# Small products reordered on two shared PSUM banks, and fewer, larger broadcast transfers, in a fused attention and mixing kernel

## The chip, the cores and the metric

One core of a Trainium2 chip runs the whole kernel. The metric is the time of one execution on the device in microseconds (us). The engines are TensorE (PE, matmuls, with PEld for its weight loads), VectorE (DVE), ScalarE (ACT), GpSimd (POOL) and SyncE (SP), which here only issues transfers; 16 DMA engines carry them. Each engine works through its own instructions in order, and semaphores tie the engines together.

## The reference

The input is 8 batches of 512 tokens of 128 values, all in float32. What is computed, cut to its core:

```python
def attn(tokens):                         # b, n = 8, 512; H = 8 key heads, QH = 16 query heads, DH = 64
    x = rmsnorm(tokens, norm_w)
    q = heads(x @ Wq); k, v = heads(x @ Wkv)
    q = l2norm(q) * (q_gamma + 1) * sqrt(DH)
    k = l2norm(k) * (k_gamma + 1) * sqrt(DH)
    sim = tanh(q @ k.T / 50) * 50 * DH ** -0.5     # two query heads to a key head
    a = softmax(where(causal, -max, sim))
    return merge(a @ v) @ Wout

def ffn(x):
    return real(ifft(fft(x) @ (w_real + 1j * w_imag))) + bias

x = x + layernorm(attn(layernorm(x)))
x = x + layernorm(ffn(layernorm(x)))
```

## The kernel before

**Tiles and loops.** The outer loop runs over the batches b = 0 to 7. Within it, i = 0 to 3 runs over pairs of key heads; each pair has two units g = 0, 1 (one query head of each key head), so that a batch has 8 units. The kernel is a software pipeline written out by hand, one `iteration` function for each engine. While the attention of batch b runs, the projections of batch b + 1 (`project`, `project_values`, flag `prep`), the output side of batch b - 1 (`post`) and the last layernorms of batch b - 2 (`late`) are worked in.

**One step i on PE.** Scores of the pair (`scores`, L379), values of the units one pair back (`values`, L397), projections of pair i of the next batch (L336), the softmax denominators of the previous pair (`denominators`, L418), and at the end of the step something else: values' projections at i = 0 and 2 (L344); `sum_squares(nb, 0)` (L356) and `out_project` (L428) at i = 1; `sum_squares(nb, 1)`, `x1_transpose` (L436) and `token_transpose(b + 2)` (L323) at i = 3.

**Two shared banks.** All of PE's small products (projections, denominators "den", sums of squares "ssq", output projection "op", transposes "xT" and "x1T", "mix") write one of two PSUM banks. `bank_sequence` lists the uses in PE's order, and they take the banks alternately. A use waits until the use before it on the same bank has been copied out (`vacant`), by DVE for "den" and "ssq", by ACT for the others.

**Norms.** Each query and key needs 1/norm. ACT squares the raw projections (`squares`), PE sums the squares of two pairs (`sum_squares`, group 0 for pairs 0 and 1, group 1 for 2 and 3), DVE takes the inverse root in a chain of 13 small instructions (`inverse_norms`, L905 to L919), SP stores the result to DRAM (`store_norms`, L265, four transfers) and spreads each row over 64 partitions (`spread_norms`, L276, six transfers of 128 KB a pair), and DVE multiplies (`normalize`, L929, L931), after which the pair's scores can run.

**Denominators.** DVE adds up the probabilities of a unit (`sums`, L944 to L949) once POOL has masked them (L780), PE sums over partitions (L418), DVE inverts (`invert`, L955), SP stores (L249) and spreads (`spread_den`, L254, four transfers of 128 KB), and DVE weighs the accumulated values (`weigh`: og, L974, one for each g; then oT, L980). The values of a unit (L397) wait until the og of the unit that had the same accumulator is done.

**Orders that the change touches.** On DVE, step i begins with `weigh` (of pair i - 2; at i = 0 and 1 of the batch before, pairs 2 and 3), then `inverse_norms(b, 1)` at i = 0 or `inverse_norms(nb, 0)` at i = 2, then `sums` of the last unit, `normalize`, `invert` of the pair before, `sums` of the first unit. On SP the order of an iteration is: residual and token loads, `store_norms(b, 1)`, `spread_norms(b, 2)`, `spread_den(b - 1, 3)`, `spread_norms(b, 3)`, `spread_den(b, 0)`, `store_norms(b + 1, 0)`, `spread_norms(b + 1, 0)`, `spread_den(b, 1)`, `spread_norms(b + 1, 1)`, the output store, `spread_den(b, 2)`. `spread_den` waits for `invert`, stores, waits for the store's landing, and spreads.

## Time and profile before

| | us |
|---|---|
| median of 3 runs (lowest to highest) | 655.64 (654.46 to 656.15) |
| profiled execution, whole | 656.39 |
| profiled execution, its span | 654.4 |
| PE busy | 570.9 |
| ACT busy | 444.0 |
| DVE busy | 428.9 |
| POOL busy | 219.1 |

The profile covers the span; 2.0 us of the execution's time lie around it. Busy times are sums over the span. A matmul's end is modelled, so a busy PE is not PE at its best rate. The granted clock of the profile is that of TensorE: 1.00 is 2.4 GHz and 0.50 is 1.2 GHz; its mean here is 0.952. In a timeline row the figures are start, duration, engine, line of the kernel, operation, what it writes and reads, count, and in brackets the idle time before it and what ended that. A wait is put down to what came last.

### The profile page before, as it was taken

The page shows a single profiled execution, that of the slowest core. Times are in us where ns is not written, and L with a number is a line of the kernel's source. Part 1 is how long each engine was busy: PE and PEld are TensorE (multiplying, and loading weights), DVE is VectorE, ACT ScalarE, POOL GpSimd, SP SyncE. Part 2 cuts the span into 40 slices and gives each one's busy share as a digit, 9 for nine tenths or more (in the row PEclk, how much of TensorE's full clock was granted, in tenths as well). Part 3 has the DMA queues.
Part 4 walks back from the last instruction along what each step waited for, and adds up shares of the span by engine and source line. Part 5 has one row for each costly group of instructions (what it writes and reads, how often), then busy time and mean ns, then how long its engine had stood idle before and what let it go on. Part 6 is the DMA issues. An engine that isn't in the chain of part 4 may idle for free.

```text
span 654.4 us, 12294 instructions
## 1 busy us (share of the span) xinstructions
PE 570.9 (87%) x4591; PEld 308.3 (47%) x4591; DVE 428.9 (66%) x1002; ACT 444.0 (68%) x516; POOL 219.1 (33%) x381
## 2 busy tenths in 40 slices
PE   6789887999699986999879987999869998688794
PEld 4345433464344633464435634456434644345363
DVE  2365745776766876578756776568755686756756
ACT  3678765868578674868758775786848686565630
POOL 2215212244323541254413532234412243223413
PEclk9899988999989997999989999899979998899898
DMA  4123122313222142412332142122423122231111
GB/s 149 39 93 117 58 84 80 121 37 124 64 72 85 50 135 70 118 53 68 105 97 86 39 141 62 55 85 62 122 53 122 50 71 84 70 114 38 53 53 33
DMA packets 46004, 52.58 MB, mean 80 GB/s; under 512 B 7025, under 2 KB 25338, under 8 KB 45946
## 3 DMA queue, kind: packets, MB, share of 16 engines
q1 hardware_dynamic: 45946, 51.81, 26.1%
q8 instruction: 36, 0.59, 0.4%
q14 instruction: 22, 0.18, 0.1%
HBM read 47.26 MB, written 4.52 MB: 79 GB/s over the span
## 4 chain that ended last, share of the span: by engine, by line
PE 37%; DMA 20%; DVE 18%; SPq 10%; ACT 6%; issue 5%; POOL 3%; DVEq 0%; POOLq 0%; ACTq 0%
DMA spread<-den_rows 12%; PE score L379 11%; PE acc L397 9%; PE bank L336 6%; DMA den_rows<-rden 6%; SPq L276 4%; SPq L254 4%; ACT prob L663 3%; POOL prob L780 2%; ACT prob L656 2%; DVE og L974 2%; PE bank L418 2%; DVE raw L931 2%; DVE rden L955 2%; PE bank L344 2%
## 5 line engine op out<-in xcount | busy, mean ns | idle before, releaser
L780 POOL TENSOR_SCALAR_AFFINE_SELECT prob<-prob 128x256 f32<-128x256 f32 x256 | 138.5, 574 | 361.1 <-ACT prob L663 361.0
L656 ACT ACTIVATE prob<-score 128x768 f32<-128x768 f32 (+1 forms) x192 | 161.4, 880 | 61.8 <-PE score L379 59.8
L379 PE MATMUL score<-raw 64*128 64x512 f32 (+3 forms) x1024 | 175.1, 473 | 2.2 <-ACT prob L656 1.3
L397 PE MATMUL acc<-prob,vs 128*64 128x512 f32 (+3 forms) x1024 | 158.4, 453 | 19.4 <-DVE og L974 19.4
L663 ACT ACTIVATE prob<-prob 128x1792 f32<-128x1792 f32 (+1 forms) x128 | 155.5, 1268 | 0.0
L397 PEld LDWEIGHTS acc<-prob,vs 128*64 128x64 f32 x1024 | 69.8, 141 | 116.5 <-issue 76.2
L379 PEld LDWEIGHTS score<-raw 64*128 64x128 f32 x1024 | 90.1, 196 | 54.9 <-issue 40.4
L944 DVE TENSOR_TENSOR p_sum<-prob 128x768 f32<-128x768 f32 x64 | 69.2, 1081 | 63.1 <-POOL prob L780 62.8
L974 DVE TENSOR_TENSOR og<-acc,spread 128x512 f32<-128x512 f32 x64 | 43.7, 688 | 87.9 <-DMA spread<-den_rows 86.7
L336 PE MATMUL bank<-xT,w_c 128*128 128x512 f32 x192 | 95.2, 626 | 1.8 <-ACT raw L611 1.8
L611 ACT COPY raw<-bank 128x512 f32<-128x512 f32 x96 | 56.0, 586 | 26.1 <-PE bank L336 25.6
L336 PEld LDWEIGHTS bank<-xT,w_c 128*128 128x128 f32 x192 | 31.1, 189 | 62.8 <-issue 37.0
L947 DVE TENSOR_TENSOR p_sum<-p_sum,prob 128x512 f32<-128x512 f32 x64 | 44.6, 697 | 18.9 <-POOL prob L780 18.5
L621 ACT ACTIVATE sq<-raw 128x1536 f32<-128x1536 f32 x32 | 47.3, 1478 | 0.3
L931 DVE SCALAR_TENSOR_TENSOR raw<-raw,gain,scale 128x512 f32<-128x512 f32 x64 | 45.5, 752 | 0.0
L955 DVE RECIPROCAL rden<-bank 128x128 f32<-128x128 f32 x32 | 30.5, 952 | 11.4 <-PE bank L418 11.1
L753 POOL TENSOR_TENSOR ln<-ln,minus_half 128x4 f32<-128x4 f32 x29 | 36.3, 1251 | 2.4
L323 PE MATMUL bank<-ident,xin 128*128 128x128 f32 x32 | 7.1, 360 | 29.5 <-DVE ssg L905 29.5
L344 PE MATMUL bank<-w_c,xT 128*128 128x512 f32 x64 | 31.7, 618 | 0.9 <-ACT vs L627 0.9
L602 ACT COPY xT<-bank 128x512 f32<-128x512 f32 x8 | 4.7, 585 | 40.5 <-PE bank L323 40.5
L751 POOL TENSOR_SCALAR ln<-ln 128x4 f32<-128x4 f32 x29 | 9.9, 342 | 59.7 <-DVE ln L883 58.6
L949 DVE TENSOR_TENSOR p_sum<-p_sum,prob 128x256 f32<-128x256 f32 x64 | 27.3, 426 | 2.2
(113 smaller groups left out, 499.1 us busy)
## 6 DMA issues: line engine op xcount, KB each, us to landing
scale<-rn_rows SPq DMA_DIRECT2D x192, 128.0 KB, 2.9
spread<-den_rows SPq DMA_DIRECT2D x124, 128.0 KB, 3.2
xin<-in_L_attn_tokens_dram SPq DMA_DIRECT2D x8, 256.0 KB, 2.8
xres<-in_L_attn_tokens_dram SPq DMA_DIRECT2D x8, 256.0 KB, 3.9
den_rows<-rden SPq DMA_DIRECT2D x31, 64.0 KB, 1.6
out_dram<-res SPq DMA_DIRECT2D x7, 256.0 KB, 3.1
rn_rows<-rn SPq DMA_DIRECT2D x64, 6.0 KB
prob<-in_L_attn_Wkv_dram SPq DMA_DIRECT2D x2, 256.0 KB, 3.4
```

Of the source, the lines that this page charges most:

```text
L336: pe.matmul(bank_of(*use)[:], w_c[:, (3 * i + k) * P:(3 * i + k + 1) * P], xT[:], start=True, stop=True).then_inc(written(*use)[0], 1)
L344: pe.matmul(bank_of("v", m, t)[:], xT[:, t * P:(t + 1) * P], w_c[:, QK:], start=True, stop=True)\
L379: mm = pe.matmul(s[:, h, at:at + N - j * P], kq[rows, 0, j * P:(j + 1) * P], kq[rows, 1 + g, j * P:N], start=True, stop=True)
L397: mm = pe.matmul(acc[h * DH:(h + 1) * DH, g, j * P:N], vs[j][b % V_BUFS][:, head * DH:(head + 1) * DH], prob[q % P_BUFS][:, P_AT[j][h]:P_A ...
L611: act.copy(raw[n % RAW_BUFS][:, k, :], bank_of("pj", m, i, k)[:]).then_inc(copied("pj", m, i, k)[0], 1)
L621: act.activation(sq[i % 2][:], raw[n % RAW_BUFS][:], ACT.Square).then_inc(sq_done, 1)
L656: act.activation(prob[q % P_BUFS][:, at:at + 2 * w].rearrange("p (g n) -> p g n", g=2), score[(UNITS * k + u) % 2][:, :, 0:w], ACT.Tanh).t ...
L663: act.activation(prob[q % P_BUFS][:, part], prob[q % P_BUFS][:, part], ACT.Exp, scale=SOFTCLAMP * DH ** -0.5).then_inc(exp_done, 1)
L780: gp.affine_select(out=blk, in_=blk, compare_op=ALU.is_ge, fill=0.0, base=0, pattern=[[0, 2], [1, P]], channel_multiplier=-1).then_inc(mas ...
L931: ve.scalar_tensor_tensor(out=kq[:, 1 + g, :], in0=kq[:, 1 + g, :], scalar=gain[:, g * PAIRS + i:g * PAIRS + i + 1], in1=by[:, 1 + g, :], ...
L944: ve.tensor_tensor(s[:], first, second, ALU.add).then_inc(sum_done, 1)
L974: ve.tensor_tensor(og[g][:], acc[:, g, :], spread[g][:], ALU.mult).then_inc(og_done, 1)
```

## The change

Three things change together.

1. On PE, `sum_squares` goes to the end of its step: behind `out_project` at i = 1, behind both transposes at i = 3. `bank_sequence` follows.
2. The spreads become fewer and larger. The norms of a pair lie in DRAM so that one row of 6 KB holds key, query 0 and query 1 of a half; two transfers of 384 KB replace six of 128 KB. The reciprocals of both g go in two transfers of 256 KB, into one tile `spread` with one semaphore. The norms are stored by one transfer of all 128 rows instead of four of 12 rows each. The indices of `mark`, `fan` and the denominators' rows follow. `spread_den` is split into `store_den` and `spread_den`, and on SP `store_den` stands ahead of `spread_norms` at i = 0 and i = 2.
3. In the last iteration DVE runs `sums` and `invert` ahead of `inverse_norms(b, 1)`, and SP has the matching order.

The diff, without the renumbered waits and the tile and semaphore declarations:

```diff
@@ bank_sequence
             elif i == 1:
-                uses += [("den", b, 0)] + [("ssq", nb, 0)] * prep + [("op", b)] * (b >= 1)
+                uses += [("den", b, 0)] + [("op", b)] * (b >= 1) + [("ssq", nb, 0)] * prep
 ...
             else:
-                uses += [("den", b, 2)] + [("ssq", nb, 1)] * prep + [("x1T", b)] + [("xT", b + 2)] * (b <= B - 3)
+                uses += [("den", b, 2), ("x1T", b)] + [("xT", b + 2)] * (b <= B - 3) + [("ssq", nb, 1)] * prep
@@ DRAM rows
-        rn_rows = nc.dram_tensor("rn_rows", [RN_ROWS, T, P], FP32, kind="Internal").ap()
-        rn_of = rn_rows.rearrange("r t n -> r (t n)")
-        den_of = den_rows.rearrange("(g h r) n -> g h (r n)", g=G, h=2)
+        rn_rows = nc.dram_tensor("rn_rows", [TILE_C, T, P], FP32, kind="Internal").ap()
+        rn_of = rn_rows[0:12].rearrange("(s k) t n -> s (k t n)", k=3)
+        den_of = den_rows.rearrange("(h g r) n -> h g (r n)", h=2, g=G)
@@ SP
-            def spread_den(b, i):
+            def store_den(b, i):
                 n = PAIRS * b + i
                 wait(sp, *copied("den", b, i))
-                for g in range(G):
-                    wait(sp, spread_done[g], 32 * n)
+                wait(sp, spread_done, 32 * n)
                 sp.dma_start(den_rows, rden[:]).then_inc(rden_stored, 16)
+
+            def spread_den(b, i):
+                n = PAIRS * b + i
                 wait(sp, rden_stored, 16 * (n + 1))
-                for g in range(G):
-                    wait(sp, og_done, G * n + g - 1)
-                    for h in range(2):
-                        sp.dma_start(spread[g][h * DH:(h + 1) * DH, :],
-                                     den_of[g, h:h + 1, 0:N].broadcast_to([DH, N])).then_inc(spread_done[g], 16)
+                wait(sp, og_done, G * n)
+                for h in range(2):
+                    src = den_of[h:h + 1, :, 0:N].broadcast_to([DH, G, N])
+                    sp.dma_start(spread[h * DH:(h + 1) * DH, :, :], src).then_inc(spread_done, 16)
@@ store_norms, spread_norms
-                for t in range(T):
-                    sp.dma_start(rn_rows[:, t, :], rn[t * TILE_C:t * TILE_C + RN_ROWS, :]).then_inc(rn_stored, 16)
+                sp.dma_start(rn_rows.rearrange("r t n -> t r n"), rn[:]).then_inc(rn_stored, 16)
 ...
-                for k in range(3):
-                    for h in range(2):
-                        r = 6 * (i % 2) + 2 * k + h
-                        sp.dma_start(scale[i % 2][h * DH:(h + 1) * DH, k, :],
-                                     rn_of[r:r + 1, :].broadcast_to([DH, N])).then_inc(scale_done[i % 2], 16)
+                for h in range(2):
+                    row = 2 * (i % 2) + h
+                    sp.dma_start(scale[i % 2][h * DH:(h + 1) * DH, :, :].rearrange("p k n -> p (k n)"),
+                                 rn_of[row:row + 1, :].broadcast_to([DH, 3 * N])).then_inc(scale_done[i % 2], 16)
@@ SP iteration
-                store_norms(b, 1)
-                spread_norms(b, 2)
+                if prep:
+                    store_norms(b, 1)
+                if post:
+                    store_den(b - 1, PAIRS - 1)
+                if prep:
+                    spread_norms(b, 2)
                 if post:
                     spread_den(b - 1, PAIRS - 1)
+                if not prep:
+                    store_norms(b, 1)
+                    spread_norms(b, 2)
                 spread_norms(b, 3)
+                store_den(b, 0)
                 spread_den(b, 0)
                 if prep:
                     store_norms(b + 1, 0)
+                store_den(b, 1)
+                if prep:
                     spread_norms(b + 1, 0)
                 spread_den(b, 1)
 ...
@@ PE iteration
                     elif i == 1:
+                        if post:
+                            out_project(b)
                         if prep:
                             sum_squares(nb, 0)
-                        if post:
-                            out_project(b)
 ...
                     else:
-                        if prep:
-                            sum_squares(nb, 1)
                         if post:
                             x1_transpose(b, p)
                         else:
                             setup_center()
                         if ahead:
                             token_transpose(b + 2)
+                        if prep:
+                            sum_squares(nb, 1)
@@ DVE weigh
-                    wait(ve, *((last_spread, g + 1) if last else (spread_done[g], 32 * (n + 1))))
-                    ve.tensor_tensor(og[g][:], acc[:, g, :], spread[g][:], ALU.mult).then_inc(og_done, 1)
+                    wait(ve, *((last_spread, g + 1) if last else (spread_done, 32 * (n + 1))))
+                    ve.tensor_tensor(og[g][:], acc[:, g, :], spread[:, g, :], ALU.mult).then_inc(og_done, 1)
@@ DVE iteration
-                        inverse_norms(b, 1)
+                        if prep:
+                            inverse_norms(b, 1)
 ...
                     elif post:
                         sums(p, UN - 1)
+                    if i == 0 and not prep:
+                        invert(p, PAIRS - 1)
+                        inverse_norms(b, 1)
 ...
-                    elif post:
+                    elif post and prep:
                         invert(p, PAIRS - 1)
```

## Rows read from the trace of the kernel before

**Rows 1.** The page, part 1: busy us (share) xinstructions.

```profile
PE 570.9 (87%) x4591; PEld 308.3 (47%) x4591; DVE 428.9 (66%) x1002; ACT 444.0 (68%) x516; POOL 219.1 (33%) x381
```

**Rows 2.** The waits view: waiter, releaser, us in total, times, longest.

```profile
DVE og L974 <- DMA spread<-den_rows: 86.7, 51, 5.8
...
PE bank L323 <- DVE ssg L905: 29.5, 6, 5.5
...
PE acc L397 <- DVE og L974: 19.4, 10, 3.3
...
PE bank L418 <- DVE p_sum L949: 13.1, 8, 5.6
```

**Rows 3.** The timeline of PE, end of batch 2 and start of batch 3.

```profile
249.54 1.52 PE L356 MATMUL bank<-sq,mark 128*32 128x128 f32 x48
...
256.73 1.08 PE L323 MATMUL bank<-ident,xin 128*128 128x128 f32 x4 [5.08 <-DVE ssg L905]
257.74 3.08 PE L379 MATMUL score<-raw 64*128 64x512 f32 x8
...
267.68 0.43 PE L418 MATMUL bank<-prob,pick 128*32 128x128 f32 x8
...
275.50 1.77 PE L379 MATMUL score<-raw 64*128 64x512 f32 x8
277.21 2.37 PE L397 MATMUL acc<-prob,vs 128*64 128x512 f32 x16
```

**Rows 4.** Windows, all engines' busy us, granted clock, DMA share, GB/s.

```profile
257.00:258.00 1.00, 1.00 (x6) 0.67 (x6) 0.90 (x4) 0.15 (x1) 0.00 (x0) 0.50 0.00 0
```

**Rows 5.** The timeline of DVE over the same stretch.

```profile
254.14 1.52 DVE L974 TENSOR_TENSOR og<-acc,spread 128x512 f32<-128x512 f32 x2 [3.61 <-DMA spread<-den_rows]
...
256.30 0.28 DVE L905 TENSOR_SCALAR ssg<-bank 128x128 f32<-128x128 f32 x1
...
260.00 0.29 DVE L919 SCALAR_TENSOR_TENSOR rn<-yxx,rn 128x128 f32<-128x128 f32 x1
264.20 1.08 DVE L944 TENSOR_TENSOR p_sum<-prob 128x768 f32<-128x768 f32 x1 [3.91 <-POOL prob L780]
...
268.83 0.96 DVE L955 RECIPROCAL rden<-bank 128x128 f32<-128x128 f32 x1
```

**Rows 6.** The timeline of SP's transfer issues, batch 3.

```profile
288.71 2.36 SPq L254 DMA_DIRECT2D spread<-den_rows  x4
...
301.69 3.95 SPq L276 DMA_DIRECT2D scale<-rn_rows  x6
305.75 0.52 SPq L249 DMA_DIRECT2D den_rows<-rden  x1
```

**Rows 7.** The page, part 6: issues, KB each, median us to landing.

```profile
den_rows<-rden SPq DMA_DIRECT2D x31, 64.0 KB, 1.6
```

**Rows 8.** The timeline of DVE, batch 3, i = 2.

```profile
293.82 0.69 DVE L974 TENSOR_TENSOR og<-acc,spread 128x512 f32<-128x512 f32 x1 [0.78 <-DMA spread<-den_rows]
...
304.39 0.95 DVE L955 RECIPROCAL rden<-bank 128x128 f32<-128x128 f32 x1
```

**Rows 9.** Windows again: first loads, norm spreads, reciprocal spreads (last columns: DMA share, GB/s).

```profile
5.00:6.00 1.00, 1.00 (x7) 1.00 (x6) 0.00 (x0) 0.00 (x0) 0.92 (x2) 1.00 0.98 380
10.00:11.00 1.00, 1.00 (x4) 0.47 (x3) 0.00 (x0) 0.04 (x1) 0.00 (x0) 1.00 0.95 257
...
266.00:267.00 1.00, 1.00 (x3) 0.30 (x2) 0.97 (x3) 0.78 (x2) 0.00 (x0) 1.00 0.57 199
...
291.00:292.00 1.00, 1.00 (x11) 1.00 (x11) 0.93 (x6) 0.00 (x0) 1.00 (x2) 1.00 0.63 172
```

**Rows 10.** The timeline of PE: values(b, 4) of batches 0 and 3.

```profile
86.36 4.04 PE L397 MATMUL acc<-prob,vs 128*64 128x512 f32 x16 [3.27 <-DVE og L974]
...
312.73 2.38 PE L397 MATMUL acc<-prob,vs 128*64 128x512 f32 x16 [1.31 <-DVE og L974]
```

**Rows 11.** The timeline of PE, last iteration, i = 0.

```profile
569.61 0.65 PE L418 MATMUL bank<-prob,pick 128*32 128x128 f32 x8 [5.55 <-DVE p_sum L949]
```

More of the change, by code:

```diff
@@ L41 @@
 LAST_WARM = 12
-RN_STEPS, RN_ROWS = 12, 12
+RN_STEPS = 12
 PAIR_W = 3 * P
@@ L126, in build @@
         rden = sb("rden", [P, P])
-        spread = [sb(f"spread{i}", [P, N]) for i in range(G)]
+        spread = sb("spread", [P, G, N])
         og = [sb(f"og{i}", [P, N]) for i in range(G)]
@@ L174, in build @@
         mask_done = sem("mask_done"); sum_done = sem("sum_done"); av_done = sem("av_done")
-        rden_stored = sem("rden_stored"); spread_done = [sem(f"spread{g}_done") for g in range(G)]
+        rden_stored = sem("rden_stored"); spread_done = sem("spread_done")
         og_done = sem("og_done"); o_done = sem("o_done")
@@ L240, in store @@
                 sp.dma_start(out_t[p], res[:]).then_inc(res_free, 16)
+            def store_den(b, i):
+                n = PAIRS * b + i
+                wait(sp, *copied("den", b, i))
+                wait(sp, spread_done, 32 * n)
+                sp.dma_start(den_rows, rden[:]).then_inc(rden_stored, 16)
             def spread_den(b, i):
                 n = PAIRS * b + i
-                wait(sp, *copied("den", b, i))
-                for g in range(G):
-                    wait(sp, spread_done[g], 32 * n)
-                sp.dma_start(den_rows, rden[:]).then_inc(rden_stored, 16)
                 wait(sp, rden_stored, 16 * (n + 1))
-                for g in range(G):
-                    wait(sp, og_done, G * n + g - 1)
-                    for h in range(2):
-                        sp.dma_start(spread[g][h * DH:(h + 1) * DH, :],
-                                     den_of[g, h:h + 1, 0:N].broadcast_to([DH, N])).then_inc(spread_done[g], 16)
+                wait(sp, og_done, G * n)
+                for h in range(2):
+                    src = den_of[h:h + 1, :, 0:N].broadcast_to([DH, G, N])
+                    sp.dma_start(spread[h * DH:(h + 1) * DH, :, :], src).then_inc(spread_done, 16)
             def store_norms(m, group):
@@ L412, in denominators @@
                         for h in range(2):
-                            rows = slice((2 * g + h) * TILE_C, (2 * g + h + 1) * TILE_C)
+                            rows = slice((2 * h + g) * TILE_C, (2 * h + g + 1) * TILE_C)
                             if t == 0:
@@ L717, in _ @@
                 wait(act, og_done, UN * B - G)
-                act.copy(spread[g][:], score[1][:, g, :]).then_inc(last_spread, 1)
+                act.copy(spread[:, g, :], score[1][:, g, :]).then_inc(last_spread, 1)
             for half in range(2):
@@ L742, in _ @@
                 for h in range(2):
-                    gp.memset(mark[h * DH:(h + 1) * DH, n, 2 * n + h:2 * n + h + 1], 1.0).then_inc(s_gp, 1)
+                    gp.memset(mark[h * DH:(h + 1) * DH, n, n + 3 * (n // 3 + h):n + 3 * (n // 3 + h) + 1], 1.0).then_inc(s_gp, 1)
             gp.wait_ge(s_gp, 3 + T + 12)
@@ L906, in inverse_norms @@
                 wait(ve, *copied(*use))
-                wait(ve, rn_stored, 64 * chain)
+                wait(ve, rn_stored, 16 * chain)
                 then(ve.tensor_scalar(ssh[:], ssg[:], -0.5, None, ALU.mult))
@@ L927, in normalize @@
                 kq, by = raw[n % RAW_BUFS], scale[i % 2]
-                wait(ve, scale_done[i % 2], 96 * (n // 2 + 1))
+                wait(ve, scale_done[i % 2], 32 * (n // 2 + 1))
                 ve.tensor_tensor(kq[:, 0, :], kq[:, 0, :], by[:, 0, :], ALU.mult).then_inc(norm_done, 1)
```

9 lines of the change are left out of this document (5 added, 4 removed).

## Prediction, made before the changed kernel was run

> **What bounds the kernel now.** I read the busy shares first: TensorE (PE) is busy 570.9 of 654.4 us, 87% [rows 1], and no other engine reaches 70%. PE is the one to look at, and the question is what stands in its 83 us of idle time. The waits view answers it [rows 2]: 29.5 us, in six waits of up to 5.5 us, lie before the token transpose (L323) and end with DVE's first instruction of the norm chain (ssg, L905); 19.4 us in ten waits lie before the value matmuls (L397) and end with og (L974); 13.1 us lie before the denominators (L418). VectorE (DVE) in its turn waits 86.7 us, 51 times, for the spread reciprocals [rows 2]. The six waits fall one to a batch, for b = 0 to 5.
>
> PE's timeline shows the pattern, here at the end of batch 2 [rows 3]: the sums of squares at 249.54, the x1 transpose after them, then nothing for 5.08 us until the token transpose at 256.73. The reason is the two banks that all small products share in turn. ("xT", b+2) uses the bank after ("ssq", nb, 1), and that one is emptied only by DVE at 256.30, queued behind the two og products (254.14) and oT of weigh(b, 2) [rows 5]. The transpose has nothing else to wait for. In the same stretch the granted clock is 0.50, that is the 1.2 GHz level, after PE's idle time [rows 4]: the eight score matmuls take 3.08 us at 257.74 against 1.77 at 275.50, and the transpose 1.08 [rows 3], about 0.4 above what four such matmuls take elsewhere.
>
> **The change, part by part.** The base is the profiled execution's own time, 656.4 us (its span is 654.4, 2.0 lie around it; the median is 655.6, 0.8 lower).
>
> *1. Sums of squares last (i = 1 and i = 3).* At i = 3 the transposes now come ahead of the sums. xT takes the bank of ("den", b, 2), which invert has emptied already; the sums take the bank of x1T, emptied by an ACT copy of 0.6 us, of which the token transpose covers nearly all. I charge 0.2 us. So PE runs through: 29.5 us of waits go [rows 2]. With them should go the slow stretch behind each: 1.3 us of scores and 0.4 of transpose, 1.7 each [rows 3], six times 10.2. Together 39.7 us. What is late next is DVE: inverse_norms(b, 1) still stands ahead of sums(p, 7). In the old order the chain ran from 256.30 to 260.29 and then DVE sat idle 3.91 us for the masks until 264.20 [rows 5]. With scores some 6.4 us earlier the masks are ready at 258.1, but the chain still ends at about 259.6; the sums end at 261.7, while PE reaches the denominators at 261.4 (267.68 less 6.3) [rows 3, 5]. That gives back 0.3 us. With the 0.2 above it is 0.5 us in six batches, 3.0 us. At i = 1 the sums move behind out_project, 3.8 us later. DVE gets to them only after weigh(b, 0), 0.9 us after their new end in batch 3; without that cover up to 0.9 us of the norm chain would slip, and its norms are needed one step later. Costed at nothing.
>
> *2. The transfers.* Per pair, six scale transfers of 128 KB become two of 384 KB, four spread transfers become two of 256 KB, and four small norm stores become one. The bytes of the spreads stay the same: 786 kB of norms and 524 kB of reciprocals. SP needs 3.95 us to issue six and 2.36 for four [rows 6], some 0.6 each, so the two saved queues are worth 2.5 and 1.2 us of SP. The rearranged rows, mark, fan and pick indices cost no instruction. One semaphore for both halves means that og of g = 0 no longer starts ahead: it waits for the whole 524 kB.
>
> *3. The order in SP's queue.* This is where the gain can be lost. At i = 0 and i = 2 the queue is now: store norms, wait for invert, store reciprocals, spread norms, spread reciprocals. Behind SP's new wait for the reciprocal (L249) stand the norm spreads, which used to be through by then at i = 0 and mostly through at i = 2 (301.69 to 305.64, then the store at 305.75) [rows 6]. Their consumer, normalize, comes more than 10 us later, so they can bear it. But the 524 kB of reciprocals now flow behind 786 kB of norms, 1311 kB together. The reciprocal store itself (1.6 us to landing [rows 7]) hides behind the norms' issue.
>
> The price follows from the transfer rate. Without traffic ahead, a spread took from its issue at 288.71 to og at 293.82, 5.1 us [rows 6, 8]; 524 kB at 172 GB/s [rows 9] are 3.05 of it, which leaves 2.05 fixed. From the end of invert to the end of the first og it is then 0.4 (store issue) + 2.05 + 1311 kB/rate + 0.7 (og), or 3.2 + 1311/rate. The nearest rows for the rate: 199 GB/s at 0.57 DMA share, when SP issued one 128 KB piece each 0.64 us (so the issue may have set it), and 257 to 380 GB/s at shares of 0.95 and 0.98 in the first microseconds, when larger transfers were queued [rows 9]. The new transfers ask for 384 KB each 0.6 us, so they are nearest to the latter; I take 257, its lower row, since that has full queues and this case has two queues of half the partitions. This gives 5.1 + 3.2 = 8.3 us.
>
> - i = 3 (values(b, 4)): invert ended at 305.34 [rows 8] and PE came to the values at 312.73 less 1.31 = 311.42 [rows 10], a lead of 6.1. The new stall is 8.3 - 6.1 = 2.2 us. The old one was 14.8 us over b = 0 to 6 (3.27, 1.12, 2.20, 1.31, 2.63, 1.36, 2.92; the first and the fourth are in [rows 10]), and after the three longest the values ran slow: 4.04 us after the 3.27 us wait against 2.38 after 1.31 [rows 10], so I add 1.7 three times: 19.9. New: seven times 2.2 plus 0.5 for a slow stretch in some, 18.9. Gain 1.0 us.
> - i = 1 (values(b, 0)): PE had no stall here. DVE now finishes invert at about 264.6 (sums to 261.7, normalize 2.0, reciprocal 0.95 [rows 5]), PE arrives at 277.21 less 6.0 = 271.2 [rows 3], a lead of 6.65. Stall 1.65 us, six times, b = 1 to 6: 9.9 us given back.
>
> *4. Last iteration.* PE waited 5.55 us for the sums of unit 7 (569.61 [rows 11]), behind the same 4.0 us norm chain. With the sums first it waits for the masks only, some 3.2 us less, and the slow stretch behind (0.65 and what follows) shortens. Against this, normalize(7, 1) comes after the reciprocal, which holds the scores of i = 1 about 1.2 us. I take 4.0 us gained. Bounds: 0 if normalize replaces the wait, 6.
>
> Sum: 39.7 - 3.0 + 1.0 - 9.9 + 4.0 = 31.8 us, and 656.4 - 31.8 = 624.6.
>
> A rule that speaks against this: the Trainium skill, page "SBUF — State Buffer", section "Door 1: The DMA port swizzle", says that partitions 0 to 63 reach only 8 of the 16 ports, each 27.2 GB/s, so a 64-partition transfer tends to 218 GB/s. Every spread here is such a transfer. The rows agree as far as they go: no window of spreads alone that I read passes 218, but none of them has full queues either.
>
> **The rivals.**
>
> - *A. The transfers run faster than I take.* At 380 GB/s [rows 9] the data take 3.45 us, the path 6.65; the stall at i = 1 vanishes and that at i = 3 is 0.55. Sum 39.7 - 3.0 + (19.9 - 3.9) + 4.0 = 56.7, or 600 us; at 350 GB/s, 603. For it: the burst row. Against: broadcast sources and half the partitions per transfer.
> - *B. Half the partitions, half the rate.* If the two halves of a spread follow each other rather than run side by side, the flow stays a little above the 199 GB/s of [rows 9]. Taken 10% higher, the data take 6.0 us, the path 9.2; stalls are 2.55 and 3.1, now long enough for slow stretches (1.0 and 1.7). Given back: 6 x 3.55 = 21.3 at i = 1, and 7 x 4.8 - 19.9 = 13.7 at i = 3. Time 656.4 - (39.7 - 3.0 - 21.3 - 13.7 + 4.0) = 650.7. This is where the port rule above leads as well.
> - *C. Slower than before.* One mechanism, the norms ahead of the reciprocals in SP's queue at i = 0 and i = 2: at the 199 GB/s of [rows 9] the data take 6.6 us, the path 9.8, the stalls 3.1 and 3.7 and both draw 1.7 of slow clock: 28.8 and 37.8 - 19.9 = 17.9. Net 39.7 - 3.0 - 28.8 - 17.9 + 4.0 = -6.0, or 662 us. It decides from about 205 GB/s down. Against: at 0.57 share the engines were not full.
> - *D. DVE instead of the bank.* The residual's 256 KB are now issued 1.3 us after the last reciprocals of a batch start, not 2.5. If that makes weigh(b, 2) 1.5 us late, the norm chain, the sums and the denominators behind it are late one for one: 6 x 1.5 = 9, or 634 us.
> - That the change doesn't do what it says (PE finding another cause to wait at L323) I give nearly nothing: xT's new bank was emptied by invert while PE still had the step's values to do.
>
> **How the numbers follow.** Chances: forecast (rates of 235 to 320 GB/s) 0.50, A 0.20, B 0.12, C 0.08, D 0.10. The range takes the forecast, D, most of A and nearly all of B, from 603 to 650 us. A measurement of this kernel can tell about 0.3% from no change. All cases but C are faster by more than that; between B and C lies a strip of rates that gives the same time: faster 0.90, same 0.02, slower 0.08.
>
> **What would show it.** No wait ended by L905 before L323; granted clock 1.0 where scores of i = 0 run; scores of i = 0 at 1.8 us. The wait of L397 for og of more than 1 us at i = 1, which was none, and near 2.2 at i = 3. DMA rates above 235 GB/s behind L276. Waits of the denominators below 1 us in batches 1 to 6, and in batch 7 near 2 instead of 5.55. I am wrong if the rate stays near 200 GB/s, if og before values(b, 0) is not late at all, or if the batches don't shorten from 76 to about 72 us.

## The result, and the profile after

The changed kernel takes 686.1 us (median), the kernel before 655.9 in the same comparison: 1.044 times as long, with an interval of 1.036 to 1.051. Some executions fall into a slower state, and the kernels' times and ratios below are taken from fast ones alone. The forecast was 624.6 us, with a range of 603 to 650. The profiled execution took 686.1 us, of which the span is 684.2.

Here are the page's part 1 and the transfers from its part 6, for the changed kernel. They answer to [rows 1] and [rows 7].

```profile
PE 582.2 (85%) x4591; PEld 313.3 (46%) x4591; DVE 424.1 (62%) x1002; ACT 443.7 (65%) x516; POOL 213.9 (31%) x381
...
L409 PE MATMUL acc<-prob,vs 128*64 128x512 f32 (+3 forms) x1024 | 176.6, 494 | 67.6 <-DVE og L986 67.6
...
scale<-rn_rows SPq DMA_DIRECT2D x64, 384.0 KB, 5.9
spread<-den_rows SPq DMA_DIRECT2D x62, 256.0 KB, 5.2
```

PE has the same 4591 instructions, is busy 11.3 us longer and idle 18.5 us longer (102.0 against 83.5 us): together the 29.8 us by which the span grew. The waits view, as [rows 2]:

```profile
DVE og L986 <- DMA spread<-den_rows: 119.1, 30, 7.6
...
PE acc L409 <- DVE og L986: 67.6, 24, 5.0
...
PE bank L430 <- DVE p_sum L961: 7.6, 10, 1.0
```

The group that led this list for PE is gone: nothing waits for ssg any more at the token transpose (L335 now). In its place the value matmuls wait 67.6 us for og, in 24 waits, against 19.4 in ten. The page shows the second half of the loss: the value matmuls themselves are busy 176.6 us against 158.4. The scores went the other way, 168.2 us from 175.1. The timeline of PE for the end of batch 2 and batch 3, as [rows 3]:

```profile
254.19 4.54 PE L409 MATMUL acc<-prob,vs 128*64 128x512 f32 x16 [4.99 <-DVE og L986]
...
268.72 0.60 PE L335 MATMUL bank<-ident,xin 128*128 128x128 f32 x4
269.83 1.52 PE L368 MATMUL bank<-sq,mark 128*32 128x128 f32 x48 [0.51 <-ACT x1T L657]
271.28 1.77 PE L391 MATMUL score<-raw 64*128 64x512 f32 x8
274.35 2.37 PE L409 MATMUL acc<-prob,vs 128*64 128x512 f32 x16 [1.30 <-DVE og L986]
...
294.41 2.37 PE L409 MATMUL acc<-prob,vs 128*64 128x512 f32 x16 [2.68 <-DVE og L986]
```

The transpose runs straight on, and the scores of i = 0 take 1.77 us, the fast time. But each batch now has three stalls at the values. I added the 24 up by their place, from the timeline of the whole run:

| place | waits | sum, us | forecast |
|---|---|---|---|
| values(b, 4), i = 3, b = 0 to 6 | 7 | 29.2 (before: 14.8) | 15.4 |
| values(b, 0), i = 1, b = 1 to 6 | 6 | 21.3 (before: 0) | 9.9 |
| i = 0, b = 1 to 7 (as at 274.35) | 7 | 6.2 (before: 0) | 0 |
| batch 0, i = 2, and i = 1 to 3 of the last iteration | 4 | 10.8 (before: 4.6) | no change |

Windows of the same run give the clock in one stall and the rate in the next; the columns are those of [rows 4]:

```profile
252.00:253.00 1.00, 0.00 (x0) 0.00 (x0) 0.00 (x0) 0.71 (x1) 0.95 (x3) 0.57 1.08 238
253.00:254.00 1.00, 0.00 (x0) 0.00 (x0) 0.55 (x1) 0.00 (x0) 0.54 (x2) 0.50 0.90 187
...
287.00:288.00 1.00, 1.00 (x5) 0.52 (x4) 0.33 (x1) 0.08 (x1) 0.00 (x0) 1.00 1.07 301
...
289.00:290.00 1.00, 1.00 (x10) 0.88 (x10) 0.00 (x0) 0.59 (x1) 0.00 (x0) 1.00 0.89 178
...
293.00:294.00 1.00, 0.00 (x0) 0.00 (x0) 0.33 (x1) 1.00 (x1) 0.00 (x0) 1.00 1.14 240
```

In the 4.99 us stall before 254.19 the granted clock goes to 0.50, the 1.2 GHz level, and the 16 value matmuls behind it take 4.54 us instead of 2.37. In the 2.68 us stall before 294.41 it stays at 1.00. From 287 to 294 the DMA engines are full (shares 0.89 to 1.14) and move 178 to 301 GB/s, 236 in the mean.

### The profile page after: what moved, and what is told of

It reads as the page before. It is cut to its first block, busy times and chain, and to the rows that moved or that the text cites. A ratio compares the mean times of both kernels' runs of the same rounds, so it can differ in the third digit from the quotient of the medians.

```text
span 684.2 us, 12056 instructions
## 1 busy us (share of the span) xinstructions
PE 582.2 (85%) x4591; PEld 313.3 (46%) x4591; DVE 424.1 (62%) x1002; ACT 443.7 (65%) x516; POOL 213.9 (31%) x381
## 4 chain that ended last, share of the span: by engine, by line
PE 37%; DMA 22%; DVE 19%; ACT 8%; SPq 5%; issue 4%; POOL 4%; DVEq 0%; POOLq 0%; ACTq 0%
DMA spread<-den_rows 20%; PE acc L409 12%; PE score L391 8%; PE bank L348 7%; PE bank L440 4%; POOL prob L792 3%; ACT prob L675 3%; DVE raw L943 3%; ACT prob L668 3%; DVE rden L967 3%; PE bank L430 2%; DVE og L986 2%; SPq L277 2%; PE bank L368 2%; SPq L258 2%
## 5 line engine op out<-in xcount | busy, mean ns | idle before, releaser
L792 POOL TENSOR_SCALAR_AFFINE_SELECT prob<-prob 128x256 f32<-128x256 f32 x256 | 128.9, 537 | 377.5 <-ACT prob L675 377.5
L409 PE MATMUL acc<-prob,vs 128*64 128x512 f32 (+3 forms) x1024 | 176.6, 494 | 67.6 <-DVE og L986 67.6
L391 PE MATMUL score<-raw 64*128 64x512 f32 (+3 forms) x1024 | 168.2, 458 | 3.3 <-DVE raw L943 2.0
L409 PEld LDWEIGHTS acc<-prob,vs 128*64 128x64 f32 x1024 | 75.4, 152 | 174.4 <-DVE og L986 82.3
L986 DVE TENSOR_TENSOR og<-acc,spread 128x512 f32<-128x512 f32 x64 | 41.3, 686 | 120.2 <-DMA spread<-den_rows 119.1
L956 DVE TENSOR_TENSOR p_sum<-prob 128x768 f32<-128x768 f32 x64 | 67.2, 1050 | 30.0 <-POOL prob L792 29.6
L348 PEld LDWEIGHTS bank<-xT,w_c 128*128 128x128 f32 x192 | 31.3, 190 | 63.2 <-issue 37.5
L763 POOL TENSOR_SCALAR ln<-ln 128x4 f32<-128x4 f32 x29 | 13.0, 448 | 78.3 <-DVE ln L895 77.6
L356 PE MATMUL bank<-w_c,xT 128*128 128x512 f32 x64 | 31.7, 618 | 0.9 <-ACT vs L639 0.9
L368 PE MATMUL bank<-sq,mark 128*32 128x128 f32 x768 | 25.4, 282 | 5.0 <-ACT x1T L657 2.5
L639 ACT COPY vs<-bank 128x512 f32<-128x512 f32 x32 | 18.6, 588 | 13.3 <-PE bank L356 13.3
```

The lines of the kernel that those rows point to most:

```text
L348: pe.matmul(bank_of(*use)[:], w_c[:, (3 * i + k) * P:(3 * i + k + 1) * P], xT[:], start=True, stop=True).then_inc(written(*use)[0], 1)
L391: mm = pe.matmul(s[:, h, at:at + N - j * P], kq[rows, 0, j * P:(j + 1) * P], kq[rows, 1 + g, j * P:N], start=True, stop=True)
L409: mm = pe.matmul(acc[h * DH:(h + 1) * DH, g, j * P:N], vs[j][b % V_BUFS][:, head * DH:(head + 1) * DH], prob[q % P_BUFS][:, P_AT[j][h]:P_A ...
L792: gp.affine_select(out=blk, in_=blk, compare_op=ALU.is_ge, fill=0.0, base=0, pattern=[[0, 2], [1, P]], channel_multiplier=-1).then_inc(mas ...
L956: ve.tensor_tensor(s[:], first, second, ALU.add).then_inc(sum_done, 1)
L986: ve.tensor_tensor(og[g][:], acc[:, g, :], spread[:, g, :], ALU.mult).then_inc(og_done, 1)
```

## The experiments

All are measured against runs of the kernel before on the same chip. The labels here are the names used below.

| kernel | time, us | ratio to before | waits for og | value matmuls busy |
|---|---|---|---|---|
| after | 686.1 | 1.044 [1.036, 1.051] | 67.6 | 176.6 |
| e1: before, only PE's order and the banks changed | 638.9 | 0.974 [0.970, 0.978] | 20.8 | 156.8 |
| e2: before with the large transfers alone | 706.3 | 1.075 [1.070, 1.081] | 59.2 | |
| g2: before with the merged reciprocals alone | 696.3 | 1.064 [1.057, 1.070] | 46.8 | 168.7 |
| e3: after, norms first in SP's queue | 695.8 | 1.060 [1.054, 1.066] | 75.7 | |
| e4: after, each transfer to all partitions | 663.2 | 1.012 [1.008, 1.017] | 54.6 | |
| f1: after, norms in six transfers again | 699.7 | 1.067 [1.061, 1.073] | 79.0 | |
| g1: after, reciprocals in four, one semaphore | 671.9 | 1.025 [1.021, 1.030] | 59.0 | 170.9 |
| f2: after, reciprocals in four, a semaphore per g | 637.0 | 0.973 [0.967, 0.978] | 33.5 | 157.0 |
| f3: after, both in small transfers again | 652.0 | 0.994 [0.990, 0.998] | 37.1 | |
| g3: f2 and norms first in the queue | 632.8 | 0.965 [0.962, 0.969] | 22.4 | |
| g4: g3, last iteration as before | 631.6 | 0.967 [0.962, 0.973] | | |

### e1: PE's order and the banks alone

```diff
-                uses += [("den", b, 2)] + [("ssq", nb, 1)] * prep + [("x1T", b)] + [("xT", b + 2)] * (b <= B - 3)
+                uses += [("den", b, 2), ("x1T", b)] + [("xT", b + 2)] * (b <= B - 3) + [("ssq", nb, 1)] * prep
...
                     elif i == 1:
-                        if prep:
-                            sum_squares(nb, 0)
                         if post:
                             out_project(b)
+                        if prep:
+                            sum_squares(nb, 0)
```

(and the same for the use at i = 1 and the work at i = 3.)

> The kernel before with the order of PE changed alone (sums of squares last at i = 1 and i = 3); transfers, SP's queue and the last iteration stay as before. Theory 1 (the bank was the bound, and the transfers lose the gain): the six waits of 29.5 us before the token transpose and their slow stretches go; DVE's norm chain gives back 3 us, and the reciprocals at i = 1, now queued behind six norm spreads of the same step, some 2 us a batch: 656 - 39.7 + 3 + 12.6 = 632 us, a ratio near 0.965. Rival (removing the wait is worth nothing since another takes its place at once): 0.99 to 1.01.

Measured: 638.9 us, 7 us above the first expectation and well below the rival's. The loss of the whole change is not in this part, which alone gains 17 us. Its waits view, and DVE's timeline ahead of the first sums of batch 3:

```profile
PE bank L418 <- DVE p_sum L949: 31.1, 17, 6.5
PE acc L397 <- DVE og L974: 20.8, 17, 3.2
```

```profile
249.63 0.69 DVE L974 TENSOR_TENSOR og<-acc,spread 128x512 f32<-128x512 f32 x1 [3.13 <-DMA spread<-den_rows]
252.41 0.69 DVE L974 TENSOR_TENSOR og<-acc,spread 128x512 f32<-128x512 f32 x1 [2.08 <-DMA spread<-den_rows]
...
253.74 0.28 DVE L905 TENSOR_SCALAR ssg<-bank 128x128 f32<-128x128 f32 x1
...
258.06 0.96 DVE L944 TENSOR_TENSOR p_sum<-prob 128x768 f32<-128x768 f32 x1
```

PE's busy time fell by 8.7 us and its idle time by 8.5. Of the idle time, 29.5 went from the transpose, but 18.0 came back at the denominators, 1.4 at the values and 1.6 at the sums of squares (L356) for ACT's copy of x1T, 0.3 us a batch where 0.2 was charged. At 260.26 PE waits 2.41 us for the sums of unit 7. DVE shows why: weigh(b, 2) waits for the reciprocals until 252.41, the norm chain of 4.3 us stands behind it, and the sums follow without a gap. SP's timeline adds what else was in flight:

```profile
245.98 2.37 SPq L254 DMA_DIRECT2D spread<-den_rows  x4
248.40 0.59 SPq L236 DMA_DIRECT2D xres<-in_L_attn_tokens_dram  x1
249.08 0.45 SPq L231 DMA_DIRECT2D xin<-in_L_attn_tokens_dram  x1
```

The og of g = 1 starts 6.43 us after the spread's issue. In the kernel before, the same two og could start 5.08 us after it (249.06 to 254.14), and the residual was issued 2.41 us after the spread as here, but the tokens only at 257.89, behind the token transpose that PE had been waiting for. That the tokens' load delays the reciprocals is argued from this order; no run separates it.

### e2 and e3: the transfers alone, and the order of the queue

e2 is the kernel before with the change's store_norms, spread_norms and spread_den, but SP's order, PE's order and the last iteration of before.

> The kernel before with the larger transfers alone: two norm spreads of 384 KB, two reciprocal spreads of 256 KB, one norm store; PE's order, SP's order and the last iteration as before. Theory 1 (two 64-partition transfers move only some 210 GB/s, so that og, which now waits for both halves of all 524 kB, comes later everywhere): the wait of DVE for the spreads grows, and the time lies at 656 to 670 us. Rival (larger transfers are harmless alone, and only the order in SP's queue costs): 645 to 656 us.

Measured: 706.3 us, far above both expectations, though in this kernel the norms stand ahead of the reciprocals' wait as before. So the loss comes with the transfers, in either order.

e3 takes the order alone out of the changed kernel:

```diff
                     store_norms(b, 1)
-                if post:
-                    store_den(b - 1, PAIRS - 1)
-                if prep:
                     spread_norms(b, 2)
                 if post:
+                    store_den(b - 1, PAIRS - 1)
                     spread_den(b - 1, PAIRS - 1)
...
                     store_norms(b + 1, 0)
-                store_den(b, 1)
-                if prep:
                     spread_norms(b + 1, 0)
+                store_den(b, 1)
                 spread_den(b, 1)
```

> The changed kernel with the order of SP's queue put back at i = 0 and i = 2: the norms are spread ahead of the wait for the reciprocals. Theory 1 (1311 kB in one stretch behind the reciprocal's wait are what costs): at i = 0 the norms flow 3 us earlier and the reciprocals go alone, so the waits of 3 to 5 us before the values at i = 1 and i = 3 fall to 0.5 to 1.5 us: some 7 us a batch, 687 - 50 = 637 us, down to 620. Rival (size of the transfers or the merged wait is what costs): it stays above 670 us.

Measured: 695.8 us, slower than the changed kernel by 1.6% of the time before. Putting the order in SP's queue back, on which part 3 of the forecast and rival C rest, takes nothing of the loss away. SP's timeline at i = 3 of batch 3 shows what the old order costs once the norms are large. First e3, then the changed kernel:

```profile
317.58 1.13 SPq L277 DMA_DIRECT2D scale<-rn_rows  x2
321.63 0.32 SPq L248 DMA_DIRECT2D den_rows<-rden  x1
324.53 1.26 SPq L258 DMA_DIRECT2D spread<-den_rows  x2
```

```profile
322.58 0.32 SPq L248 DMA_DIRECT2D den_rows<-rden  x1
323.00 1.13 SPq L277 DMA_DIRECT2D scale<-rn_rows  x2
324.21 1.26 SPq L258 DMA_DIRECT2D spread<-den_rows  x2
325.56 1.20 SPq L277 DMA_DIRECT2D scale<-rn_rows  x2
```

In e3 the spread is issued 2.90 us after its store, in the changed kernel 1.63 us. The small store in e3 goes behind norms already in flight. At the 13 places of this kind e3 takes 2.2 to 4.5 us for it, the changed kernel 1.6 to 1.7. That this is all of e3's loss was not tested; g3 below has such gaps too, up to 4.2 us, and is among the fastest kernels here.

### e4: every transfer to all 128 partitions

```diff
-                    src = den_of[h:h + 1, :, 0:N].broadcast_to([DH, G, N])
-                    sp.dma_start(spread[h * DH:(h + 1) * DH, :, :], src).then_inc(spread_done, 16)
+                    src = den_of[h:h + 1, 0, 0:N].broadcast_to([P, N])
+                    sp.dma_start(spread[:, h, :], src).then_inc(spread_done, 16)
```

(the norms likewise, each transfer half the columns. One row now serves all 128 partitions, so this kernel leaves out the rows that belong to the other half, and its output is not that of the reference.)

> The changed kernel, but each spread writes all 128 partitions with half the columns instead of 64 partitions with all of them: as many transfers, of the same bytes, in the same order. One row goes to both halves, so the norms and reciprocals of the second half are those of the first; that part of the result is left wrong. Theory 1 (a transfer to 64 partitions moves little over 210 GB/s, one to 128 some 300 or more): the time from the issue of a reciprocal spread to its landing falls from a median of 5.2 us to under 4, and the kernel from 687 to 640 us or less. Rival (the rate is set by many engines reading one row of DRAM, or by the size of the pieces): landing stays at 5 us, the kernel within 1% of 687.

Measured: 663.2 us (two runs), between the two. The bytes, the semaphores and the order are those of the changed kernel, so some 21 to 23 us hang on the form of the transfers, and the rest does not. SP issued a reciprocal transfer in 0.37 us instead of 0.61. The time from issue to landing, which the first expectation wanted under 4 us, hardly moved: a median of 5.0 us instead of 5.2 for the reciprocals, and 5.5 instead of 5.9 for the norms. So the gain is there, and the reason expected for it is not shown.

### m1: the transfers alone on an idle chip

The whole computation is left out. Each kind of transfer is issued, waited for, and followed by the next, six times over, in one run.

> No part of the kernel but transfers, each kind waited for before the next, six times over; the result is a copy of the input, so the whole computation is left out. Kinds: one of 384 KB to 64 partitions; one of 384 KB to 128 partitions; two of 384 KB, one to each half; two of 384 KB to all partitions; six of 128 KB, alternating halves; two of 256 KB in 2 KB pieces, one to each half; two of 384 KB to each half from rows that are not repeated; two of 384 KB to the same half. Theory P (a transfer to one half moves at about 215 GB/s whatever it reads): one to a half takes 2.2 + 1.8 = 4.0 us to land, one to all 3.2; one to each half as long as two to the same half, some 5.8; the rows not repeated as slow as the repeated ones. Theory R (many engines reading the same row are what slows): half and all take the same, the rows not repeated land 1 us or more earlier. Theory Q (two transfers to different halves overlap well): halves land near 4.4 us, two to the same half near 5.8.

SP's timeline of one round. The time of a kind is from its issue to the next kind's issue; the first kind comes again in the last row.

```profile
52.60 0.47 SPq L112 DMA_DIRECT2D half_one<-in_L_attn_tokens_dram  x1
56.52 0.33 SPq L112 DMA_DIRECT2D all_one<-in_L_attn_tokens_dram  x1
59.93 1.10 SPq L112 DMA_DIRECT2D halves_two<-in_L_attn_tokens_dram  x2
65.85 0.81 SPq L112 DMA_DIRECT2D alls_two<-in_L_attn_tokens_dram  x2
70.54 3.67 SPq L112 DMA_DIRECT2D pieces_six<-in_L_attn_tokens_dram  x6
76.75 1.28 SPq L112 DMA_DIRECT2D dens_two<-in_L_attn_tokens_dram  x2
81.69 1.13 SPq L112 DMA_DIRECT2D plain_two<-in_L_attn_tokens_dram  x2
87.65 1.10 SPq L112 DMA_DIRECT2D same_half_two<-in_L_attn_tokens_dram  x2
```

One 393 kB transfer to half the partitions takes 3.92 us and two take 5.92: the second costs 2.00 us, or 197 GB/s. To all partitions it is 3.41 and 4.69, so 1.28 us, or 307 GB/s. The other rounds scatter: over all six the second transfer to half the partitions costs 1.68 to 2.00 us (197 to 234 GB/s), the second to all partitions 1.25 to 1.28 us in four rounds and 1.94 and 2.91 in two. It makes no difference whether the two go to different halves or to the same one (5.92 and 5.83), nor whether one row is repeated or 64 rows are read (5.92 and 5.96). So two transfers to the two halves do not run side by side to any gain. The Trainium skill, page "SBUF — State Buffer", section "Door 1: The DMA port swizzle", puts a transfer to partitions 0 to 63 on 8 of 16 ports, 218 GB/s at most; the 197 agrees with it, but three of the six rounds give 222 to 234. Six pieces take 6.21 us where two transfers take 5.92: in an idle chip the size is worth 0.3 us here and at most 0.5 in any round.

### f1, f2, f3: which transfer must stay small

f1 puts the norms of the changed kernel back into six transfers, f2 the reciprocals into four with the old semaphore for each g, f3 does both. f2 is this:

```diff
-                for h in range(2):
-                    src = den_of[h:h + 1, :, 0:N].broadcast_to([DH, G, N])
-                    sp.dma_start(spread[h * DH:(h + 1) * DH, :, :], src).then_inc(spread_done, 16)
+                for g in range(G):
+                    for h in range(2):
+                        src = den_of[h:h + 1, g, 0:N].broadcast_to([DH, N])
+                        sp.dma_start(spread[h * DH:(h + 1) * DH, g, :], src).then_inc(spread_done[g], 16)
...
-                    wait(ve, *((last_spread, g + 1) if last else (spread_done, 32 * (n + 1))))
+                    wait(ve, *((last_spread, g + 1) if last else (spread_done[g], 32 * (n + 1))))
```

> The changed kernel with the norms of a pair in six transfers of 128 KB again instead of two of 384 KB; the reciprocals stay in two of 256 KB. Theory 1 (what is slow is the flow of the 384 KB norm spreads around the reciprocals): most of the loss goes, 687 to 650 us or less. Rival (the merged reciprocals with one semaphore are what costs): it stays at 675 to 690.

> The changed kernel with the reciprocals in four transfers of 128 KB and a semaphore for each g again; the norms stay in two of 384 KB. Theory 1 (the norm spreads cost): little changes, 675 to 685 us, the first og some 1 us earlier. Rival (the merged reciprocals cost): 650 us or less.

> All of the change but the size of the transfers: PE's order, SP's order and the last iteration as changed, norms in six and reciprocals in four transfers of 128 KB. Both theories: the loss of the larger transfers is gone and the time lies near PE's order alone (639 us): 630 to 642 us; below 636 if the order of SP's queue and the last iteration are worth something by themselves.

Measured: f1 699.7, f2 637.0, f3 652.0 us. The merged reciprocals carry the loss: 49 us from f2 to the changed kernel by the medians, 47 by the ratios. Small norms cost 14 us beside merged reciprocals (after to f1) and 15 us beside split ones (f2 to f3). f3 misses its expectation of 630 to 642 and lies 13 us above e1, from which it differs by SP's order, the single norm store and the last iteration (and a wait of SP for both og instead of one). SP's timeline of f3, i = 3 of batch 3, shows a reason:

```profile
306.17 0.32 SPq L249 DMA_DIRECT2D den_rows<-rden  x1
306.58 3.67 SPq L280 DMA_DIRECT2D scale<-rn_rows  x6
310.35 2.47 SPq L260 DMA_DIRECT2D spread<-den_rows  x4
```

In the changed order the norms are issued between the reciprocals' store and their spread. With six of them the spread leaves 4.2 us after its store at all 13 such places of f3 (and 4.2 to 4.6 in f1), with two 1.65. So the large norms are a gain in this order, and the timeline points at SP's time for issuing. In the old order the sign depends on the reciprocals: beside split ones the kernel with large norms is faster by 6 us (e1, 638.9, against g3 below, 632.8), beside merged ones slower by 10 us (g2, below, 696.3, against e2, 706.3). What makes the difference was not tested. The og products of f2 at i = 1 of batch 3, in DVE's timeline:

```profile
272.56 0.69 DVE L988 TENSOR_TENSOR og<-acc,spread 128x512 f32<-128x512 f32 x1 [5.18 <-DMA spread<-den_rows]
273.63 0.69 DVE L988 TENSOR_TENSOR og<-acc,spread 128x512 f32<-128x512 f32 x1 [0.38 <-DMA spread<-den_rows]
```

### g1 and g2: one wait for both, or larger transfers?

g1 is f2 with a single semaphore again, so it has the four small transfers and the changed kernel's wait:

```diff
-                        sp.dma_start(spread[h * DH:(h + 1) * DH, g, :], src).then_inc(spread_done[g], 16)
+                        sp.dma_start(spread[h * DH:(h + 1) * DH, g, :], src).then_inc(spread_done, 16)
...
-                    wait(ve, *((last_spread, g + 1) if last else (spread_done[g], 32 * (n + 1))))
+                    wait(ve, *((last_spread, g + 1) if last else (spread_done, 64 * (n + 1))))
```

> The changed kernel with the reciprocals in four transfers of 128 KB (g = 0 first), but still one semaphore that og waits on for all four. It parts two causes inside the merged reciprocals. Theory H (the head start of g = 0 is what is lost: its half no longer lands ahead): 680 to 700 us, as the changed kernel or slower by the two extra issues. Theory S (the size of the two transfers is what is slow): 640 to 650 us, as with four transfers and two semaphores (637).

Measured: 671.9 us, between the two expectations, so both causes have a share. Its waits, and the same place as above in DVE's timeline:

```profile
PE acc L410 <- DVE og L987: 59.0, 24, 4.7
```

```profile
284.62 1.29 DVE L987 TENSOR_TENSOR og<-acc,spread 128x512 f32<-128x512 f32 x2 [6.52 <-DMA spread<-den_rows]
```

The two og products now start together. PE stalls 2.85 us there instead of 1.33, and at i = 3 3.48 instead of 2.26. Over the run the waits for og grow by 25.5 us and the value matmuls by 13.9, as the sixteen behind a stall run slow at 11 of 24 places instead of 4 of 17; 7.8 us less are waited at the denominators. The wait alone costs 35 us, and the step from four pieces to two (g1 to the changed kernel) 12 to 14 us more.

g2 checks it from the other side: the kernel before, with merged reciprocals as the only edit (its six norm transfers and all its orders kept).

> The kernel before with the merged reciprocals alone: two transfers of 256 KB and one semaphore; norms in six pieces, all orders as before. Both theories: this one edit carries most of the loss seen with all transfers changed (706 us): 690 to 710 us. Rival (it costs only together with larger norm transfers): 655 to 670.

Measured: 696.3 us, 40 us above before. The waits for ssg stay (31.3 us) and those for og go from 19.4 to 46.8. So e2's surprise was this edit in the main; the large norms add the other 10.

### g3 and g4: the best of both, and the last iteration

g3 is f2 with e3's diff on top.

> PE's order, the last iteration and the norms in two transfers of 384 KB as changed; the reciprocals in four pieces with two semaphores, and SP's queue with the norms ahead of the reciprocal's wait, as before. Expected: at i = 0 and i = 2 the norms flow earlier and the reciprocals go nearly alone, which moves the first og 0.5 to 1 us forward against the version with the reciprocal's store first (637 us): 625 to 637 us. Rival (the store of the reciprocals now lands behind 786 kB of norms, 1.5 us or more later, and gives it back): 637 to 650.

Measured: 632.8 us, ratio 0.965 [0.962, 0.969], faster than the kernel before and than the changed one. Its waits:

```profile
PE bank L429 <- DVE p_sum L960: 23.2, 16, 3.0
PE acc L408 <- DVE og L985: 22.4, 16, 3.0
```

With each g on its own the order may do what part 3 feared: norms first is 4 us faster (637.0 to 632.8), but the two intervals overlap. g4 takes part 4 out of g3: inverse_norms stands ahead of the sums again in the last iteration.

```diff
-                        if prep:
-                            inverse_norms(b, 1)
+                        inverse_norms(b, 1)
...
-                    if i == 0 and not prep:
-                        invert(p, PAIRS - 1)
-                        inverse_norms(b, 1)
...
-                    elif post and prep:
+                    elif post:
                         invert(p, PAIRS - 1)
```

> The best version so far (g3_best_of_both) with the last iteration as before: the norm chain of batch 7 ahead of the sums of unit 7 again, on DVE and on SP. If the moved sums are worth what was forecast, this is 4 us slower than the 633 us with them (635 to 639); rival (the later normalize takes the gain back): 631 to 634, the same.

Measured: 631.6 us, the same. The first wait at the denominators in that iteration is 6.46 us in g4 and 2.62 in g3, so the edit shortens the wait that it aims at, and the 3.8 us do not reach the end. Over the run g3 waits 22.4 us for og where g4 waits 19.1.

## Why the prediction was wrong

**What bounds the kernel: right.** The six waits at the token transpose were there for the bank, and went in e1 and in the changed kernel alike. The slow scores behind them went too.

**Part 1, 39.7 less 3.0: the first term right, the second mis-sized.** e1 gains 17.2 us of span instead of 36.7. I gave back 0.5 us a batch, and DVE gives back 18.0 us at the denominators. Counted from the end of the reciprocal of den(b, 2) (247.4 before, 244.4 in e1), I had the sums end after 14.3 us and PE at the denominators after 14.0; in e1 these are 15.8 and 13.5 us. DVE is the later one by 2.3 us, not 0.3, because weigh(b, 2) and the chain behind it start later than forecast. That is rival D's mechanism, a late weigh(b, 2) that holds the denominators one for one. It had a chance of 0.10 and a price of 9 us. The busy time fell by 8.7 us where 10.2 were forecast.

**Parts 2 and 3, the step that failed: the cost of the merged reciprocals.** The forecast put the loss of the head start into one formula, 3.2 us + 1311 kB/rate, and so charged the merging with the 262 kB of the second g: about 1.0 us at 257 GB/s, 13 us over 13 steps. Measured, it is 47 to 49 us, 35 by the one wait and 12 to 14 by the size. Three things were wrong in it:

*The path.* From the end of the reciprocal to the end of the first og it was forecast as 8.3 us. DVE's timeline of the changed kernel at i = 1 and i = 3 of batch 3, and SP's at i = 1:

```profile
283.93 0.95 DVE L967 RECIPROCAL rden<-bank 128x128 f32<-128x128 f32 x1
...
293.67 1.29 DVE L986 TENSOR_TENSOR og<-acc,spread 128x512 f32<-128x512 f32 x2 [6.33 <-DMA spread<-den_rows]
...
321.60 0.95 DVE L967 RECIPROCAL rden<-bank 128x128 f32<-128x128 f32 x1
...
332.50 1.29 DVE L986 TENSOR_TENSOR og<-acc,spread 128x512 f32<-128x512 f32 x2 [4.32 <-DMA spread<-den_rows]
```

```profile
284.91 0.33 SPq L248 DMA_DIRECT2D den_rows<-rden  x1
285.33 1.13 SPq L277 DMA_DIRECT2D scale<-rn_rows  x2
286.56 1.27 SPq L258 DMA_DIRECT2D spread<-den_rows  x2
287.92 1.19 SPq L277 DMA_DIRECT2D scale<-rn_rows  x2
```

The first of the two products ends near 294.36, so the path is 9.5 us from 284.88; at i = 3 it is 10.6 (322.55 to 333.19). PE's leads were as forecast: 291.73 less 284.88 is 6.85 (6.65 forecast), and 6.1 at i = 3 (6.1 forecast). The order of the issues and the leads held, and only the data took longer: from the norms' issue at 285.33 to og 8.34 us, less the 2.05 fixed 6.3, which makes 1311 kB flow at 208 GB/s, and 176 at i = 3. I had taken 257, from a window of first loads. The engines moved 236 GB/s in the mean of those seven windows. The next pair's norms are issued at 287.92, while the reciprocals are in flight, and I had left their 786 kB out. That they take the difference is argued from the sum (the windows from 285 to og hold 1.73 MB, not 1.31), not tested. The Trainium skill, page "SBUF — State Buffer", section "Door 1: The DMA port swizzle", whose 218 GB/s stood ahead of the rivals, spoke for the lower rate: the 208 and 176 lie under it, the 236 of the windows, with transfers to both halves in flight, over it.

*The clock.* I charged 0.5 us a step for it at i = 3 and none at i = 1. The sixteen value matmuls behind the stalls took 4.53 or 4.54 us in eight of the 24 places, 3.38 to 4.06 in five, and 2.37 or 2.38 in the other eleven; over the 13 stalls of i = 1 and i = 3 the excess is 22 us. The length of the stall does not settle it: the 2.68 us before 294.41 drew no slow stretch, nor did 3.66 us in batch 0, but 2.81 us in batch 5 did. The old slow stretches at i = 3 were worth 4.0 us, where I had counted 5.1.

*The steps without norms ahead.* I priced them at nothing. There too og of g = 0 has lost its head start: at i = 0, 6.2 us in seven stalls. f2 has one there, 2.24 us in batch 7.

**Part 4: wrong.** 4.0 us forecast, nothing measured (g3 and g4). The lower bound, that something replaces the wait, was the answer, though g3 and g4 do not show that it is normalize.

**The sum.** By place, the miss is 31 less 9.9 at i = 1 (21.3 of stall and 9.3 of slow clock), 42 less 18.9 at i = 3 (29.2 and 12.8), and 6.2 at i = 0: 50 of the 61.5 us between 624.6 and 686.1. Another 6.2 are waits for og in batch 0 and the last iteration, 10.8 where 4.6 were. The batches grew from 76 to 80.5 us, where 72 were forecast.

By the experiments the same miss divides otherwise, as an estimate from differences: the merging cost 47 to 49 us where 13 were charged, e1 gained 17.2 where 36.7 were forecast, and part 4 nothing where 4.0 were. That is 34 to 36, 19.5 and 4.0, or 58 to 60 of the 61.5. The two accounts can both hold, as waits move: in the changed kernel PE waits only 7.6 us at the denominators, not e1's 31.1, and stands at the values instead.

**Rivals.** A falls: no window read there is near 380, and the queues are full at 236. B and C had the right term, the rate. C, at 199 GB/s, had stalls of 3.1 and 3.7 us, where 3.5 and 4.2 came in the mean, and gave 662. It had the right sign and a chance of 0.08, but its named mechanism, the queue order, is not what costs here: e3 takes that order out of the changed kernel, and it gets slower. The cause that holds, the single wait, was in the forecast as a sentence, with no rival and no chance of its own.

**What stays open:** how the 12 to 14 us of the step from four pieces to two, and e4's 21 to 23 us, divide between rate, landing time and SP's issue. e4 gained with the same single wait; its landing times fell by 0.2 us in the median and SP's issue by 0.24 us a reciprocal transfer, and no run separates these. Which of its differences from e1 costs f3 its 13 us is argued from SP's timeline alone.

## What to carry to other kernels

Before transfers are merged, ask which part the first consumer needs and whether another engine waits for just that part: here the merged wait cost 35 us of 655, though the transfers, their bytes and their order stayed the same. Keep a semaphore for each piece of what sits on the path. Merging what nobody waits for in pieces (the norms) gained 14 to 15 us where its issues stood between a store and a spread on the path; in the other order it gained 6 us once and lost 10 us once, so it has to be measured. And price a transfer by the windows with the same kind of destination and by all that is issued while it flies, not only by what is ahead of it; this last is argued from one pair of sums.

## What the runs showed of the hardware

- On an otherwise idle chip one more 393 kB transfer to 64 partitions costs 1.68 to 2.00 us (197 to 234 GB/s), and to 128 partitions 1.25 to 1.28 us in four of six rounds (307 to 315 GB/s). Repeated rows or separate ones make no difference (5.92 and 5.96 us for the pair), and two to different halves are no faster than two to the same half (5.92 and 5.83). All this is from the one run m1.
- SP needs 0.6 us to issue a transfer to 64 partitions, whether it has 128, 256 or 384 KB, and 0.37 us (reciprocals) or 0.42 us (norms) to 128 partitions (e4). So the large norms saved SP 2.8 us a pair and hardly any data time (5.92 against 6.21 us in m1).
- A small store issued behind large transfers in flight holds up the spread that waits for it: it follows 2.2 to 4.5 us after the store at 13 places of e3, against 1.6 us where no norms are ahead (247.49 to 249.06 in the kernel before).
- A stall of PE does not set the clock by its length alone: 16 value matmuls took 2.37 us behind stalls of 2.68 and 3.66 us, and 3.88 us behind one of 2.81 us (changed kernel).
